# Graph network kernel: edge products of the attention scores one step ahead, and weighted one-hots built by ScalarE

### Which function is being tuned?

```python
# first model: attention by relation, summed over the source
edge_h = jnp.concatenate([ent_embedding[src], rel_embedding[rel], ent_embedding[dst]], axis=1)
edge_m = jnp.einsum('ef,df->ed', edge_h, W_e1)
powers = -jax.nn.leaky_relu(edge_m @ W_e2[0], negative_slope=ALPHA)
edge_e = jnp.exp(powers)
e_rowsum = jax.ops.segment_sum(edge_e, src, num_segments=N)
h_prime = jax.ops.segment_sum(edge_e[:, None] * edge_m, src, num_segments=N)
...
# second model: multi-head attention with edge attributes (64 wide)
e = (edge_attr @ We).reshape(-1, H, C)
k_j = k[src] + e
v_j = v[src] + e
logits = jnp.sum(q[dst] * k_j, axis=-1) / np.sqrt(C)
```

### Which lines change?

In the second model's scores, the transposes of the attributes, their copy by ScalarE and the products with We are made for step k + 1 in step k; the first ones stand before the loop, and the last turns of the loops of TensorE and ScalarE are written out after them. In TensorE's order the edge products now come right behind the query products and ahead of the one-hots' transposes. The operations are the same. The other models' scores go through the same code, with only their last turns written out.

In the first model's edge pass the weighted one-hots are built on ScalarE: for each column Abs(label - iota) ahead of time, one step early, and then Relu(weight - weight * distance), after the exponential and one copy that negates the weight. VectorE's four compare-and-multiply operations a step go. Its four compares of the relation one-hots become one operation with 512 columns.

```diff
@@ -1001,64 +1001,85 @@
                                           start=True, stop=True)
                         m.then_inc(s_q.sem, 1)
 
+                    def turn_attrs(i, k, b):
+                        pe.wait_ge(s_attr[k].sem, i * 16 + 16)
+                        pe.sem_inc(s_gate2.sem, 1)
+                        for j in range(U):
+                            m = pe.transpose(PS[0:ED, 6 + b, j * P:(j + 1) * P], RING2[:, k, j, :], ident[:, :])
+                        m.then_inc(s_at.sem, 1)
+
+                    def edges(b, n):
+                        pe.wait_ge(s_atc.sem, n)
+                        for j in range(U):
+                            m = pe.matmul(PS[:, 4 + b, j * P:(j + 1) * P], ATT[:, b, j, :], WE, start=True, stop=True)
+                        m.then_inc(s_e.sem, 1)
+
+                    def turn_of(i, last):
+                        tiles = tiles_of(pe, ENG.PE, bt, i * C + U)
+                        for k in range(T):
+                            b = k % 2
+                            more = mha and not (last and k == T - 1)
+                            if more:
+                                turn_attrs(i + (k + 1) // T, (k + 1) % T, 1 - b)
+                            pe.wait_ge(s_ohc.sem, i * T + k + 2)
+                            pe.wait_ge(s_done.sem, i * T + k + 4)
+                            products(1 - b, tiles[k * U:(k + 1) * U])
+                            if more:
+                                edges(1 - b, i * T + k + 2)
+                            pe.wait_ge(s_oh.sem, i * T + k + 3)
+                            turn_one_hots(b)
+
                     for b in range(2):
                         pe.wait_ge(s_oh.sem, b + 1)
                         turn_one_hots(b)
+                    if mha:
+                        turn_attrs(0, 0, 0)
                     pe.wait_ge(s_ohc.sem, 1)
                     products(0, tiles_of(pe, ENG.PE, bt, 0))
-                    with pe.Fori(0, G) as i:
-                        tiles = tiles_of(pe, ENG.PE, bt, i * C + U)
-                        for k in range(T):
-                            b = k % 2
-                            if mha:
-                                pe.wait_ge(s_attr[k].sem, i * 16 + 16)
-                                pe.sem_inc(s_gate2.sem, 1)
-                                for j in range(U):
-                                    m = pe.transpose(PS[0:ED, 6 + b, j * P:(j + 1) * P], RING2[:, k, j, :], ident[:, :])
-                                m.then_inc(s_at.sem, 1)
-                            pe.wait_ge(s_ohc.sem, i * T + k + 2)
-                            pe.wait_ge(s_done.sem, i * T + k + 4)
-                            products(1 - b, tiles[k * U:(k + 1) * U])
-                            pe.wait_ge(s_oh.sem, i * T + k + 3)
-                            turn_one_hots(b)
-                            if mha:
-                                pe.wait_ge(s_atc.sem, i * T + k + 1)
-                                for j in range(U):
-                                    m = pe.matmul(PS[:, 4 + b, j * P:(j + 1) * P], ATT[:, b, j, :], WE,
-                                                  start=True, stop=True)
-                                m.then_inc(s_e.sem, 1)
+                    if mha:
+                        edges(0, 1)
+                    with pe.Fori(0, G - 1) as i:
+                        turn_of(i, False)
+                    turn_of(G - 1, True)
 
                 @block.scalar
                 def _(act):
                     def copy_one_hots(b):
                         act.activation(OHT[:, b, :, :], turned(b), ACT.Copy).then_inc(s_ohc.sem, 1)
 
+                    def load_attrs(i, k):
+                        act.dma_start(RING2[:, k, :, :], d_attr[bass.ds(i, 1), :, k * U:(k + 1) * U, :]
+                                      .rearrange("g p c d -> (g p) c d")).then_inc(s_attr[k].sem, 16)
+
+                    def copy_attrs(b, n):
+                        act.wait_ge(s_at.sem, n)
+                        act.activation(ATT[:, b, :, :].rearrange("p a d -> p (a d)"), PS[0:ED, 6 + b, :], ACT.Copy)\
+                           .then_inc(s_atc.sem, 1)
+
+                    def turn_of(i, left):
+                        for k in range(T):
+                            b, g, n = k % 2, (k + 1) // T, (k + 1) % T
+                            if mha and g < left:
+                                copy_attrs(1 - b, i * T + k + 2)
+                                if g + 1 < left:
+                                    load_attrs(i + g + 1, n)
+                            act.wait_ge(s_ohT.sem, i * T + k + 3)
+                            act.wait_ge(s_q.sem, i * T + k + 1)
+                            copy_one_hots(b)
+
+                    if mha:
+                        for k in range(T):
+                            load_attrs(0, k)
                     for b in range(2):
                         act.wait_ge(s_ohT.sem, b + 1)
                         copy_one_hots(b)
-                    def attrs(i, k):
-                        act.dma_start(RING2[:, k, :, :], d_attr[bass.ds(i, 1), :, k * U:(k + 1) * U, :]
-                                      .rearrange("g p c d -> (g p) c d")).then_inc(s_attr[k].sem, 16)
-
-                    def turn_of(i, last):
-                        for k in range(T):
-                            b = k % 2
-                            if mha:
-                                act.wait_ge(s_at.sem, i * T + k + 1)
-                                if not last:
-                                    attrs(i + 1, k)
-                                act.activation(ATT[:, b, :, :].rearrange("p a d -> p (a d)"), PS[0:ED, 6 + b, :], ACT.Copy)\
-                                   .then_inc(s_atc.sem, 1)
-                            act.wait_ge(s_ohT.sem, i * T + k + 3)
-                            act.wait_ge(s_q.sem, i * T + k + 1)
-                            copy_one_hots(b)
-
                     if mha:
-                        for k in range(T):
-                            attrs(0, k)
-                    with act.Fori(0, G - 1) as i:
-                        turn_of(i, False)
-                    turn_of(G - 1, True)
+                        copy_attrs(0, 1)
+                        load_attrs(1, 0)
+                    with act.Fori(0, G - 2) as i:
+                        turn_of(i, 3)
+                    turn_of(G - 2, 2)
+                    turn_of(G - 1, 1)
 
                 @block.sync
                 def _(sp):
@@ -1433,17 +1454,19 @@
             RA = over(XT, 0, [T, U, W0])
             junk = over(XT, 2304, [U, P])
             I1 = over(XT, 4608, [T, U], U32)
-            SC = over(XT, 4640, [T, 4, U])
+            SC = over(XT, 4640, [T, 5, U])
             HOT = over(FW, 0, [T, U, P])
             ONE = over(FW, 2048, [T, U, P], BF16)
             ONET = over(FW, 3072, [T, U, P])
             sem = Phase()
-            s_done, s_v, s_oh, s_t, s_tc, s_rel, s_w, s_sum = (sem(tag + x) for x in
-                                                               ("_done", "_v", "_oh", "_t", "_tc", "_rel", "_w", "_sum"))
+            s_done, s_v, s_oh, s_t, s_tc, s_rel, s_hot, s_sum = (sem(tag + x) for x in
+                                                               ("_done", "_v", "_oh", "_t", "_tc", "_rel", "_hot", "_sum"))
             s_gate = sem(tag + "_gate")
             s_land = sem.rows_moved(T)
             landed = 16 * U
-            per = 5 + U
+            per = 4 + U
+            made = 3
+            s_made = sem(tag + "_made")
             sums = PS[:, 0:2, :].rearrange("p b (a d) -> p (b a) d", d=256)
             rels = lambda k: PS[:, 2 + k % 2 * 4:4 + k % 2 * 4, :].rearrange("p b (a d) -> p (b a) d", d=256)
             turned = lambda k: PS[:, 4 + k % 2, 0:256].bitcast(BF16)
@@ -1478,9 +1501,7 @@
                 @block.vector
                 def _(dve):
                     def rel_one_hots(k, at):
-                        for j in range(U):
-                            ins = dve.tensor_scalar(ONE[:, k, j, :], iota16[:, :], rdl[:, bass.ds(at + j, 1)], None, ALU.is_equal)
-                        ins.then_inc(s_oh.sem, 1)
+                        one_hot(dve, ONE[:, k, :, :], rdl, at).then_inc(s_oh.sem, 1)
 
                     def add(t, tiles):
                         for j in range(U):
@@ -1501,7 +1522,7 @@
                         tiles = tiles_of(dve, ENG.DVE, sbt, i * C, C + U)
                         t = Step(s_v, i, T * per)
                         for k in range(T):
-                            total, leaky, weight, own = (SC[:, k, n, :] for n in range(4))
+                            total, leaky, own = (SC[:, k, n, :] for n in (0, 1, 3))
                             for j in range(U):
                                 ins = dve.scalar_tensor_tensor(junk[:, j, :], iota[:, :], sdl[:, bass.ds(i * C + (k * U + j), 1)],
```

(51 more changed lines are left out.)

### Where does the old version spend its time?

One profiled execution on the slowest core, in us unless ns is written; L12 is line 12 of the kernel. 1 busy time (PEld: TensorE's weight loads), 2 busy tenths in 40 slices (PEclk: granted clock), 3 DMA queues, 4 the chain that ended last, 5 costly groups with the idle time before them and its releaser, 6 DMA issues. The chain is left out here.

```text
span 11013.5 us, 139169 instructions
## 1 busy us (share of the span) xinstructions
PE 5527.9 (50%) x26198; PEld 4509.2 (41%) x26199; DVE 7467.9 (68%) x17820; ACT 2702.5 (25%) x4979; POOL 5887.9 (53%) x5976
## 2 busy tenths in 40 slices
PE   0101466656466666646564554165444456444455
PEld 0101255555155555535323444154444345444344
DVE  9999577777444444488414666888666688666688
ACT  5422111111011111156210111064111156111156
POOL 0057677777444444435005777153777544777644
PEclk9755556566555555578875666587555578555578
DMA  0012222224133333324286555043333333334333
GB/s 12 0 36 50 52 51 51 51 51 48 43 110 120 120 120 120 105 76 125 76 238 184 154 154 155 23 124 87 103 103 103 81 97 109 103 103 104 85 92 113
DMA packets 958780, 1027.46 MB, mean 93 GB/s; under 512 B 118102, under 2 KB 715903, under 8 KB 958707
## 3 DMA queue, kind: packets, MB, share of 16 engines
q1 hardware_dynamic: 740819, 586.17, 18.0%
q0 software_dynamic: 187936, 413.32, 15.9%
q10 hardware_dynamic: 29952, 27.28, 0.8%
HBM read 666.25 MB, written 360.04 MB: 93 GB/s over the span
## 5 line engine op out<-in xcount | busy, mean ns | idle before, releaser
L999 PE MATMUL psum<-sb_qt,sb_fw 128*128 x6688 | 1769.2, 444 | 2072.1 <-DVE sb_xt L889 2066.6
L999 PEld LDWEIGHTS psum<-sb_qt,sb_fw 128*128 128x128 f32 x6688 | 1509.8, 319 | 2316.4 <-issue 2316.4
L894 POOL DMA_INDIRECT sb_xt<-scr_tab_xl,sb_xt x1664 | 1608.7, 967 | 674.3 <-issue 504.3
L1034 ACT ACTIVATE sb_fw<-psum 128x512 f32<-128x512 bf16 x840 | 501.6, 597 | 3709.9 <-PE psum L993 3709.9
L1287 PE MATMUL psum<-sb_xt,sb_fw 128*128 128x132 f32 (+2 forms) x6656 | 1116.2, 325 | 531.9 <-DVE sb_xt L1223 352.7
L894 POOL DMA_INDIRECT sb_xt<-scr_tab_kv,sb_xt x832 | 794.1, 955 | 877.4 <-DVE sb_xt L889 673.4
L1287 PEld LDWEIGHTS psum<-sb_xt,sb_fw 128*128 128x128 f32 x6656 | 980.1, 226 | 668.7 <-ACT sb_fw L1315 403.4
L894 POOL DMA_INDIRECT sb_xt<-scr_tab_msg,sb_xt x832 | 805.4, 968 | 482.3 <-issue 235.7
L894 POOL DMA_INDIRECT sb_xt<-scr_tab_dst,sb_xt x880 | 845.4, 961 | 281.3 <-issue 263.8
L885 POOL TENSOR_TENSOR sb_fw<-sb_iota,sb_dlm 128x512 f32<-128x512 bf16 x416 | 478.5, 1154 | 747.3 <-POOLq L136 425.9
L885 POOL TENSOR_TENSOR sb_fw<-sb_iota,sb_dl 128x512 f32<-128x512 bf16 x416 | 472.9, 1139 | 617.6 <-PE psum L1287 342.3
(11 more groups left out here) (386 smaller groups left out, 11846.2 us busy)
## 6 DMA issues: line engine op xcount, KB each, us to landing
sb_xt<-scr_spill SPq DMA_DIRECT2D x832, 256.0 KB, 3.0
scr_spill<-sb_xt SPq DMA_DIRECT2D x624, 256.0 KB, 2.3
scr_spill<-sb_tt SPq DMA_DIRECT2D x208, 256.0 KB, 2.4
scr_tab_msg<-sb_fw SPq DMA_DIRECT2D x50, 1024.0 KB, 5.3
scr_tab_msg<-sb_fw SPq DMA_DIRECT2D x25, 2048.0 KB, 16.3
scr_attr<-sb_la SPq DMA_DIRECT2D x208, 128.0 KB, 1.8
sb_xt<-scr_attr ACTq DMA_DIRECT2D x208, 128.0 KB, 2.6
sb_xt<-scr_tab_xl,sb_xt POOLq DMA_INDIRECT x1664, 2.6
```

Source lines behind the costliest of these rows:

```text
L894: pool.indirect_dma_start(out=ring[:, j, :], out_offset=None, in_=table, in_offset=bass.IndirectOffsetOnAxis(ap=idx[:, j:j + 1], axis=0))\
L999: m = pe.matmul(qps(b)[:, j, 0:qw], OHT[:, b, j, :], qt[:, bass.ds(tiles[j], 1), :].rearrange("p a q -> p (a q)"), start=True, stop=True)
L1034: act.activation(OHT[:, b, :, :], turned(b), ACT.Copy).then_inc(s_ohc.sem, 1)
```

### How long did it take before?

| | |
|---|---|
| median time | 10,995.72 us (10,991.34 to 10,996.99, 3 runs) |
| the profiled execution | 11,015.32 us, span 11,013.5 us |
| busy, share of the span | PE 50%, PEld 41%, DVE 68%, ACT 25%, POOL 53% |
| first edge pass, 1,335 to 2,765 us | busy PE 865, DVE 1,107, ACT 151, POOL 1,051 us; granted clock 0.61 |
| of it the weighted one-hots, L1521 | 249 us, 357 ns each |
| second model's scores, 3,072 to 4,662 us | busy PE 1,098, DVE 689, ACT 247, POOL 789 us; granted clock 0.56 |

### What was expected?

It took TensorE to bound the second model's scores at 5.4 us a step and GpSimd's gathers the first edge pass: 10,996 - 466 - 15 = 10,515 us, range 10,420 to 10,630.

### Did it help?

Change in run time: -4.4%.

The changed kernel takes 10,513.19 us (10,511.38 to 10,519.16, 4 runs) against 10,995.28 us before; the ratio is 0.9564, 95% interval 0.9552 to 0.9577, so 482 us less. The profiled execution has a span of 10,511.3 us, 502 us less than the profiled one before; that one, at 11,015.32 us, lay 20 us above the median of its kernel.

What follows compares the result with a forecast made beforehand.

Steps and rivals of the forecast that it cites:

- the gain in the scores: Second model's scores: 2.24 us saved a step, 208 times, 466 us.
- the gain of 15 in the first edge pass: First edge pass: GpSimd's gathers are the limit; only the last twelve steps and small waits can gain, 15 us.
- this ring: Second model's scores: VectorE idles 4.2 us a step for edge products, TensorE 2.4 for VectorE's step; the lead opens it.
- the new step at 5.4 us: Second model's scores: busiest engine alone remains, TensorE at 5.28 to 5.62 us a step, granted clock 0.56.
- side case: Second model's scores: if the clock rose, GpSimd would hold the step at about 5.05 us, saving 540.
- The reason for a small figure: First edge pass: GpSimd's gathers and gaps make 1,407 us, hardly any waiting for VectorE; the change removes no gather.
- the last twelve steps: First edge pass: steps without attribute gathers, which with small waits were to gain 15 us.
- ten small operations: First edge pass, ScalarE: ten more at 0.2 to 0.3 us each, about 3.5 us of 6.5, off the path.
- The feared switch of functions: First edge pass: changing functions lengthens ScalarE's step by over 5.2 us beyond 3.5, about 11,030 us; slower 0.03.

### Why the prediction came out right, and which of its steps did not

The forecast was 10,515 us and the kernel takes 10,513. The direction and the main mechanism hold; the closeness is luck in part, since three terms were off and cancelled: the gain in the scores was 60 us larger than forecast, the gain of 15 in the first edge pass did not come, and a loss of 47 us was not in the sum.

**The main cause: VectorE and TensorE stopped taking turns.** In the second model's scores (208 steps) VectorE used to wait 866 us for the edge products of its own step, which stood in TensorE's order behind a product that waited for VectorE's last step. With the edge products a step ahead this wait is gone and the stage went from 1,602 to 1,077 us, 524 less. With only this part of the change the whole kernel went from 10,993.0 to 10,466.8 us. The prediction named this ring, in which each engine waits for the other, and the waits at its two ends. It is two effects: with the edge products moved in front of the waiting product, but nothing taken ahead, the stage took 1,300.5 us. The order gave 301 us. The lead gave the other 223; without it TensorE stood 245 us waiting for ScalarE's copy of the attributes.

**The size of this term was too small, 466 us for 524.** The prediction put the new step at 5.4 us by TensorE's busy time, 5.28 to 5.62 us, taken at the old clock, and kept as a side case that the clock rises and GpSimd's gathers hold the step at about 5.05 us, a saving of 540. The clock did rise, the granted share going from 0.56 to 0.71 over the stage, TensorE's busy time shrank from 5.28 to 4.3 us a step, and GpSimd works without a break at 5.13 us. With one of the four gathers left out the stage fell by another 251 us, at a clock of 0.91: TensorE was not the limit. The side case was the nearer one. The Trainium skill, "TensorE: Matmul & The Clock Gate", section "What's actually happening", says that the clock is halved when the engine has been idle and full when it has been busy. The rise from 0.56 to 0.71 agrees with it; both are means over a stage of its two levels.

**The first edge pass gave nothing, where 15 us were forecast.** The reason for a small figure was right: GpSimd's gathers fill that pass, 1,403 of 1,430 us after as 1,407 before. It takes 1,450 us for 1,448. VectorE's busy time fell by 203 us in it and its wait for gathered rows rose from 109 to 279. The prediction gave the 15 us to the last twelve steps, which have no attribute gathers, and to small waits; they did not show.

**The step that was missing: what the shorter program does to loops behind it.** The first edge pass part alone makes the kernel 47 us slower, 10,993.0 to 11,040.0, and nearly all of it in code that it doesn't touch: 26 us in the second model's aggregation, 13 in the third's and 4 in the third's scores. It takes forty instructions out of VectorE's program and thereby moves every later loop. In the second model's aggregation two gaps of VectorE between instructions grow in each of 52 turns, 0.19 to 0.27 us behind the branch and 1.13 to 1.24 behind a load of registers. The turn grows by 0.4 to 0.5 us, more than the two gaps together; the engines wait for each other there, but how 0.2 us become 0.4 is not shown. Forty fillers of one element each behind the pass, which put the later code back in its place, took the changed kernel from 10,513.2 to 10,481.9 us and both aggregations to 455 and 417 us, their times before. So the place is the cause of 31 of the 47 us, with everything else of the change as it was. In a kernel with the first edge pass untouched, 24 such fillers cost 31.5 us, in other loops: 6 in the third model's aggregation and 20 in one of the fourth's.

Why a place is good or bad stays open, as does the cause of the other 15 us; 5 to 9 of them lie in the first edge pass itself (1,450 us in the changed kernel and 1,455 with the fillers, against 1,446 with the scores part alone), whose own loop has the gap behind VectorE's branch at 0.29 us for 0.16. Another 4 lie in the second model's scores with the fillers. The Trainium skill, "Runtime: NRT & Kernel Launch", section "Instruction fetch mechanics", says that an engine's instructions are fetched in blocks, mostly hidden, and that a taken branch out of the fetched window stalls. Whether the gaps seen here are fetches no run shows: one of them is behind a branch, as that rule would have it, but others lie in straight code.

**ScalarE's extra work was off the path, but mis-sized in its parts.** The prediction took 0.2 to 0.3 us for each of ten small operations. There are nine, and the eight large ones among them take 0.39 and 0.48 us. The sum was near all the same, 3.7 us a step for 3.5 forecast: ScalarE's busy time in the pass went from 151 to 810 us of 1,430, over 220 steps. GpSimd still fills the pass beside it. The feared switch of functions did not occur: no table load stands between the start and the end of the pass in the trace. The loss that was feared from it was put too high besides: a step longer by 5.2 us than 3.5 is 2.2 over the 6.5 of the pass, 484 us in 220 steps, and so gives 10,999 us and not 11,030. The Trainium skill, "ScalarE: Activation LUTs", section "What ACT_TABLE_LOAD costs", gives 93 ns for each operand that is a pointer to one value a partition; the trace agrees, 389 ns with one and 482 with two. By that section's figures an operation on 128 columns with one pointer takes an estimated 386 ns.

In sums: 526 us from the scores part alone, less 47 from the first edge pass part alone, is 479; measured together, 482. The forecast was 466 and 15, 481. The three sets of runs can be set side by side, as the kernel before took 10,995.3, 10,993.0 and 10,992.8 us in them.

### What carries over to other kernels?

When a ring between two engines opens, take the busy time of each remaining engine at the clock that it will then have, and look at the engines whose instructions do not get shorter with it; here the bound was GpSimd's gathers (0.95, 0.98 and 1.00 us each at granted clocks of 0.56, 0.71 and 0.91) at 5.1 us a step, not TensorE at 5.4. Before a restructuring, try the order alone: moving independent work in front of a waiting product gave 301 of 524 us here. Work taken off an engine that isn't the stage's limit gained nothing here and cost 47 us elsewhere: time each part alone. Where unchanged loops differ, compare the gaps between one engine's own instructions before believing a story about data or contention. The "issue" time shows only some of them: in the second model's aggregation it went from 11.3 to 15.8 us, in the third's it was 15.3 with the scores part alone and 15.4 with both, while the stage went from 417 to 434. And compare several traces of a kernel before reading a difference of 20 us in 11,000.

### What did the runs show of the hardware that was not expected?

The place of a loop in VectorE's program moves fixed gaps of about 0.1 us in and out of it: behind the branch, from start to start, 0.16 to 0.19 us in one place and 0.27 to 0.31 in another, for the same loop. In a loop whose engines wait for each other this made 22 us of 454. What is lost depends on where in the turn the gap lies: in the third model's aggregation one gap grew by as much as another shrank, 0.11 us, and the turn grew by 0.28.

The granted clock did not follow the busy share alone. Over the second model's scores it was 0.56 in the kernel before with TensorE busy 69% of the stage (1,098 of 1,590 us), 0.55 with the edge products moved alone, TensorE busy 81% (1,039 of 1,288 us) and a wait of 1.2 us in each step, 0.71 in the changed kernel at 83% (884 of 1,060) and 0.91 with three gathers at 85% (686 of 808).
